# Adjacency product in three-way splits: 51 of 64 tiles split in 17 runs of three, one tile of seven runs copied by VectorE, and the h2 products one run later

### What is the reference?

```python
h = jnp.maximum(_layernorm(x, axis=-1), 0.0)        # x: 8192 x 128
x = x + ((1.0 - 0.1) * (adj @ h) + 0.1 * L0_gnn_h)  # adj: 8192 x 8192, float32
```

### What was edited?

The 13 unsplit tiles have a list of their own, and the 51 others form 17 runs of three (`chunk` in the code), each of three neighbouring tiles, which may lie in two units. An unsplit tile stands ahead of 13 of the runs. In seven runs ScalarE writes `a1` of two tiles only, and VectorE copies the third from `lead`. TensorE does the `a2` products of a run behind the `a1` products of the next run, and they, counted by `a2_used`, now free the units. As the number of runs is odd, the loops are written out for two blocks, with the slots exchanged. In block 0 the first 39 tiles are multiplied unsplit, and the split begins at run 10.

```diff
-SPLIT = (3, 3)
+WIDE = 3
+PLAIN = (0, 4, 8, 12, 19, 32, 33, 34, 38, 42, 49, 53, 57)
+SPLIT = tuple(k for k in range(64) if k not in PLAIN)
+CHUNKS = len(SPLIT) // WIDE
+PLAIN_AHEAD = (1, 1, 1, 1, 0, 1, 1, 1, 0, 1, 1, 1, 0, 1, 1, 1, 0)
+COPIED = (2, 4, 6, 8, 10, 12, 14)
...
+            def wait_for_room(i, u):
+                j, v = (i, u - RING) if u >= RING else (i - 1, u + UNITS - RING)
+                if isinstance(j, int) and j == 0 and (v + 1) * TILES_U <= PLAIN_FIRST:
+                    sp.wait_ge(unit_used, v + 1)
+                else:
+                    sp.wait_ge(a2_used, chunk(j, last_chunk(v)) + 1)
...
+            def leading_products(i, odd, c, first):
+
+                pe.wait_ge(a1_ready, chunk(i, c) + 1)
+                for t in (1, 2, 0):
+                    if t == 0 and c in COPIED:
+                        pe.wait_ge(a1_copied, copies(i, c) + 1)
+                    mm = nc.tensor.matmul(small[:, :], h1_sb[:, c * WIDE + t, :], a1_sb[:, slot(odd, c), t, :],
+                                          start=(first and t == 1), stop=False)
                 mm.then_inc(a1_used, 1)
...
+            def whole_block(i, odd):
+
+                for c in range(CHUNKS):
+                    if c == 0:
+                        pe.wait_ge(large_taken, i)
+                    for p in plains_ahead(c):
+                        plain_product(i, p)
+                    cross_products(i, odd, c)
+                    if c == 0:
+                        pe.wait_ge(out_ready, i)
+                    leading_products(i, odd, c, c == 0)
+                    if c > 0:
+                        trailing_products(i, odd, c - 1)
+                trailing_products(i, odd, CHUNKS - 1)
...
+                nc.scalar.activation(lead_of(s), adj_of(c), ACT.Copy, scale=BELOW).then_inc(lead_ready, 1)
+                if reused(i, c):
+                    act.wait_ge(a1_used, n - SLOTS + 1)
+                    act.wait_ge(a2_pool, n - SLOTS + 1)
+                t0 = 1 if c in COPIED else 0
+                nc.scalar.activation(a1_sb[:, s, t0:WIDE, :], adj_of(c, t0), ACT.Copy,
+                                     scale=BELOW).then_inc(a1_ready, 1)
...
+            def trailing_parts(i, odd, c):
+
+                s, n = slot(odd, c), chunk(i, c)
+                dve.wait_ge(lead_ready, n + 1)
+                if reused(i, c):
+                    dve.wait_ge(d_used, n - SLOTS + 1)
+                nc.vector.scalar_tensor_tensor(d_sb[:, s, :, :], lead_of(s).bitcast(F32), 1.0 + 1.0 / HALF, adj_of(c),
+                                               ALU.mult, ALU.subtract).then_inc(d_ready, 1)
+                if c in COPIED:
+                    if reused(i, c):
+                        dve.wait_ge(a1_used, n - SLOTS + 1)
+                    nc.vector.tensor_copy(a1_sb[:, s, 0:1, :], lead_of(s, 0, 1).bitcast(F32)).then_inc(a1_copied, 1)
+                if reused(i, c):
+                    dve.wait_ge(a2_used, n - SLOTS + 1)
+                nc.vector.tensor_tensor(a2_sb[:, s, 0:1, :], adj_of(c, 0, 1), lead_of(s, 0, 1).bitcast(F32),
+                                        ALU.subtract).then_inc(a2_dve, 1)
```

More of the change, by code:

```diff
@@ L33 @@
 TILES_U = 4
-SPLIT = (3, 3)
-TILES_G = TILES_U * len(SPLIT)
-SPLIT_G = sum(SPLIT)
+TILES_G = 8
+WIDE = 3
+RING = 8
+X_RING = 4
+PLAIN = (0, 4, 8, 12, 19, 32, 33, 34, 38, 42, 49, 53, 57)
+SPLIT = tuple(k for k in range(64) if k not in PLAIN)
+CHUNKS = len(SPLIT) // WIDE
+PLAIN_AHEAD = (1, 1, 1, 1, 0, 1, 1, 1, 0, 1, 1, 1, 0, 1, 1, 1, 0)
 FIRST = 10
-RING = 8
-EARLY = 5
-X_RING = 4
+COPIED = (2, 4, 6, 8, 10, 12, 14)
+EARLY_AT = (0, 6, 12, 19, 27, 0, 7, 13)
+EARLY = 31
+BASE_AT = (11, 13)
 SLOTS = 2
@@ L44, with first_tile, plains_ahead, last_chunk @@
 BELOW = 1.0 - 2.0 ** -13
+def first_tile(c):
+    return SPLIT[c * WIDE]
+def plains_ahead(c):
+    return range(sum(PLAIN_AHEAD[:c]), sum(PLAIN_AHEAD[:c + 1]))
+def last_chunk(u):
+    return max(min(c for c in range(CHUNKS) if k in SPLIT[c * WIDE:(c + 1) * WIDE] or
+                   k in [PLAIN[p] for n in range(c + 1) for p in plains_ahead(n)])
+               for k in range(u * TILES_U, (u + 1) * TILES_U))
 def gnn_layer(nc, adj_t, x_t, h_t, out_t):
@@ L52, in gnn_layer, with chunk, slot, reused @@
     LAPS = UNITS // RING
[L53 to L61, removed]
+    N_SPLIT = len(SPLIT)
+    SPLIT_AT = [sum(k < g * TILES_G for k in SPLIT) for g in range(GROUPS + 1)]
+    PLAIN_FIRST = first_tile(FIRST)
+    assert F == P and UNITS * TILES_U == KT == len(PLAIN) + N_SPLIT and BLOCKS * BT == KT and UNITS % RING == 0
+    assert TILES_G == 2 * TILES_U == 2 * BT and BLOCKS % 2 == 0 and N_SPLIT == CHUNKS * WIDE
+    assert all(first_tile(c) + 2 == SPLIT[c * WIDE + 2] for c in range(CHUNKS)) and sum(PLAIN_AHEAD) == len(PLAIN)
+    assert all(first_tile(c) // (RING * TILES_U) == (first_tile(c) + 2) // (RING * TILES_U) for c in range(CHUNKS))
+    def chunk(i, c):
+        return (i - 1) * CHUNKS + (CHUNKS - FIRST + c)
+    def slot(odd, c):
+        return (c + odd + FIRST) % SLOTS
+    def reused(i, c):
+        return not (isinstance(i, int) and i == 0 and c < FIRST + SLOTS)
+    def copies(i, c):
+        before = sum(n < c for n in COPIED)
+        late = sum(n >= FIRST for n in COPIED)
+        if isinstance(i, int) and i == 0:
+            return before - (len(COPIED) - late)
+        return late + (i - 1) * len(COPIED) + before
+    def unit_landed(i, u):
+        return i * (16 * LAPS) + 16 * (u // RING + 1)
     with ExitStack() as ctx:
@@ L70, in gnn_layer @@
         x_sb = sb("x_sb", [P, X_RING * TILES_G, P])
[L71 to L79, removed]
+        plain_h = sb("plain_h", [P, len(PLAIN), F])
+        h1_sb = sb("h1_sb", [P, N_SPLIT, F], F32R)
+        h2_sb = sb("h2_sb", [P, N_SPLIT, F], F32R)
+        e_sb = sb("e_sb", [P, N_SPLIT, F], F32R)
+        adj_sb = sb("adj_sb", [P, RING * TILES_U, BM])
+        early_h = sb("early_h", [P, EARLY, F])
+        a1_sb = sb("a1_sb", [P, SLOTS, WIDE, BM], F32R)
+        a2_sb = sb("a2_sb", [P, SLOTS, WIDE, BM], F32R)
+        d_sb = sb("d_sb", [P, SLOTS, WIDE, BM], F32R)
         base_sb = sb("base_sb", [P, BM])
@@ L99, in gnn_layer, with unsplit, group_of, unsplit_of @@
         small = ctx.enter_context(nc.psum_tensor("small", [P, BM], F32))
-        lead = ctx.enter_context(nc.psum_tensor("lead", [P, SLOTS * N_SPLIT, BM], F32R))
+        lead = ctx.enter_context(nc.psum_tensor("lead", [P, SLOTS * WIDE, BM], F32R))
         def rows(g, k):
-            return lead[:, g % ROWS * 2 + k // BT, k % BT * F:(k % BT + 1) * F].bitcast(F32)
+            return lead[:, (g + 1) % ROWS * 2 + k // BT, k % BT * F:(k % BT + 1) * F].bitcast(F32)
+        def unsplit(k):
+            if k in PLAIN:
+                return plain_h[:, PLAIN.index(k), :]
+            g = k // TILES_G
+            return early_h[:, EARLY_AT[g] + SPLIT.index(k) - SPLIT_AT[g], :]
+        def group_of(part, g):
+            return part[:, SPLIT_AT[g]:SPLIT_AT[g + 1], :]
+        def unsplit_of(g):
+            return early_h[:, EARLY_AT[g]:EARLY_AT[g] + SPLIT_AT[g + 1] - SPLIT_AT[g], :]
+        def adj_of(c, t0=0, t1=WIDE):
+            at = first_tile(c) % (RING * TILES_U)
+            return adj_sb[:, at + t0:at + t1, :]
+        def lead_of(s, t0=0, t1=WIDE):
+            return lead[:, s * WIDE + t0:s * WIDE + t1, :]
         begin_loaded = sem("begin_loaded")
@@ L128, in gnn_layer @@
         a2_pool = sem("a2_pool")
+        a2_used = sem("a2_used")
         d_ready = sem("d_ready")
@@ L174, in load_block_unit @@
                     load_base(i, group, half)
-            with sp.Fori(0, BLOCKS // 2 - 1) as pair:
+            for u in range(UNITS):
+                load_block_unit(1, u, 0, 1)
+            with sp.Fori(1, BLOCKS // 2) as pair:
+                for u in range(UNITS):
+                    load_block_unit(pair * 2, u, pair, 0)
                 for u in range(UNITS):
                     load_block_unit(pair * 2 + 1, u, pair, 1)
[L179 to L182, removed]
             store(BLOCKS)
@@ L195, in scaled_cross_h @@
                 pool.wait_ge(e_ready, g + 1)
-                part = e_sb[:, g * SPLIT_G:(g + 1) * SPLIT_G, :]
+                part = group_of(e_sb, g)
                 nc.gpsimd.tensor_scalar(part, part.bitcast(F32), HALF, 1.0, ALU.mult, ALU.mult).then_inc(h_split, 1)
[L199 to L206, removed]
-                    pool.wait_ge(base_loaded, i * 32 + 32)
[L208 to L216, removed]
+            def trailing_parts(i, odd, c):
+                s, n = slot(odd, c), chunk(i, c)
+                base_at = BASE_AT[isinstance(i, int) and i == 0]
+                if c == base_at:
+                    pool.wait_ge(base_loaded, i * 32 + 32)
+                pool.wait_ge(a1_ready, n + 1)
+                if reused(i, c):
+                    pool.wait_ge(a2_used, n - SLOTS + 1)
+                nc.gpsimd.tensor_tensor(a2_sb[:, s, 1:WIDE, :], adj_of(c, 1),
```

(180 more changed lines are left out.)

39 lines of the change are left out of this document (11 added, 28 removed).

### What did one profiled run look like?

How to read it: one execution, slowest core, us unless ns; L and a number is a source line. 1 busy time by engine, 2 the same in 40 slices (tenths; PEclk the granted TensorE clock), 3 DMA queues, 4 the chain that set the end, 5 groups by cost and what they waited for, 6 DMA issues and landing times.

```text
span 779.8 us, 10651 instructions
## 1 busy us (share of the span) xinstructions
PE 772.5 (99%) x2878; PEld 534.4 (69%) x2878; DVE 634.8 (81%) x703; ACT 728.1 (93%) x574; POOL 628.0 (81%) x292
## 2 busy tenths in 40 slices
PE   8999999999999999999999999999999999999998
PEld 5556677676676776767767667677676776766765
DVE  6988878888888878788787887878878788788885
ACT  4899999999999999999999999999999999999995
POOL 0249898888888888888888989888898888989886
PEclk9999999999999999999999999999999999999999
DMA  8999999999999999999999999999999999999980
GB/s 351 418 419 412 388 374 356 404 349 391 364 361 395 349 383 371 368 384 345 405 363 377 369 355 393 365 391 357 366 381 363 392 355 383 353 356 407 367 343 13
DMA packets 45113, 285.32 MB, mean 366 GB/s; under 512 B 5041, under 2 KB 5041, under 8 KB 12337
## 3 DMA queue, kind: packets, MB, share of 16 engines
q1 hardware_dynamic: 45072, 285.23, 94.4%
q10 hardware_dynamic: 32, 0.00, 0.0%
HBM read 281.02 MB, written 4.19 MB: 366 GB/s over the span
## 4 chain that ended last, share of the span: by engine, by line
PE 92%; DVE 4%; ACT 2%; DMA 1%; issue 0%; SPq 0%; POOL 0%; DVEq 0%; POOLq 0%; ACTq 0%
PE large L266 27%; PE large L273 22%; PE small L290 22%; PE small L281 22%; DMA x_sb<-x_t 1%; DVE stats L407 1%; DVE e_sb L475 1%; DVE h_sb L469 1%; ACT a_sb L386 1%; ACT lead L381 1%; ACT early_h L346 0%; POOL a_sb L211 0%; DVE square L438 0%; DVE gap L415 0%; DVE var L426 0%
## 5 line engine op out<-in xcount | busy, mean ns | idle before, releaser
L211 POOL TENSOR_TENSOR a_sb<-adj_sb,a_sb 128x1024 fp32r<-128x1024 f32 x246 | 591.3, 2407 | 103.8 <-ACT a_sb L386 101.9
L522 DVE SCALAR_TENSOR_TENSOR d_sb<-lead,adj_sb 128x1536 fp32r<-128x1536 f32 x246 | 431.8, 1755 | 119.5 <-ACT lead L381 119.5
L386 ACT ACTIVATE a_sb<-adj_sb 128x1536 fp32r<-128x1536 f32 x246 | 366.0, 1488 | 28.6 <-PE small L281 0.6
L381 ACT ACTIVATE lead<-adj_sb 128x1536 fp32r<-128x1536 f32 x246 | 353.2, 1436 | 0.3 <-DVE a_sb L526 0.3
L273 PE MATMUL large<-d_sb,e_sb 128*128 128x512 f32 x738 | 311.8, 531 | 0.2 <-DVE d_sb L522 0.2
L266 PE MATMUL large<-adj_sb,plain_h 128*128 128x512 f32 x492 | 250.8, 591 | 0.0
L273 PEld LDWEIGHTS large<-d_sb,e_sb 128*128 128x128 f32 x738 | 138.7, 188 | 130.8 <-issue 117.8
L290 PE MATMUL small<-a_sb,h_sb 128*128 128x512 f32 x738 | 210.2, 393 | 0.3 <-POOL a_sb L211 0.2
L281 PE MATMUL small<-a_sb,h_sb 128*128 128x512 f32 x738 | 209.7, 392 | 0.0
L526 DVE TENSOR_TENSOR a_sb<-adj_sb,lead 128x512 fp32r<-128x512 f32 x246 | 166.5, 677 | 0.0
L290 PEld LDWEIGHTS small<-a_sb,h_sb 128*128 128x128 f32 x738 | 138.5, 188 | 33.0 <-issue 1.1
(11 more groups left out here) (29 smaller groups left out, 93.4 us busy)
## 6 DMA issues: line engine op xcount, KB each, us to landing
adj_sb<-adj_t SPq DMA_DIRECT2D x256, 1024.0 KB, 6.1
base_sb<-h_t SPq DMA_DIRECT2D x16, 256.0 KB, 5.7
xrow_sb<-x_t SPq DMA_DIRECT2D x16, 256.0 KB, 5.9
out_t<-out_sb SPq DMA_DIRECT2D x16, 256.0 KB, 5.6
x_sb<-x_t SPq DMA_DIRECT2D x7, 512.0 KB, 13.4
x_sb<-x_t SPq DMA_DIRECT2D x2, 256.0 KB, 3.0
touch<-adj_t ACTq DMA_DIRECT2D x1, 0.2 KB, 2.5
```

The costliest lines, as they stand in the source:

```text
L211: nc.gpsimd.tensor_tensor(a2_sb[:, s, 1:N_SPLIT, :], adj_sb[:, u % RING, 1:N_SPLIT, :], a1_sb[:, s, 1:N_SPLIT, :].bitcast(F32), ALU.subtra ...
L381: nc.scalar.activation(lead[:, s * N_SPLIT:(s + 1) * N_SPLIT, :], adj_sb[:, u % RING, 0:N_SPLIT, :], ACT.Copy, scale=BELOW).then_inc(lead_ ...
L386: nc.scalar.activation(a1_sb[:, s, :, :], adj_sb[:, u % RING, 0:N_SPLIT, :], ACT.Copy, scale=BELOW).then_inc(a1_ready, 1)
L522: nc.vector.scalar_tensor_tensor(d_sb[:, s, :, :], a1, 1.0 + 1.0 / HALF, a[:, 0:N_SPLIT, :], ALU.mult, ALU.subtract).then_inc(d_ready, 1)
```

### What were the times without the change?

| | before |
|---|---|
| time, median of 3 runs | 781.42 us (780.79 to 781.89) |
| the profiled execution's own time | 781.82 us |
| its span | 779.8 us |
| TensorE busy | 772.5 us, 99% |
| ScalarE busy | 728.1 us, 93% |
| VectorE busy | 634.8 us, 81% |
| GpSimd busy | 628.0 us, 81% |
| chain that ended last | TensorE 92% |
| granted TensorE clock | 1.00 |
| DMA | 366 GB/s over the span |

### Faster or slower?

The edit cost 3.0% of the run time.

The changed kernel takes 804.24 us (median of 4 runs, 803.88 to 806.63) against 781.48 us: 1.030 times the time before, 95% interval 1.028 to 1.032. It is slower by 22.8 us. The profiled execution took 803.88 us with a span of 801.5 us.

What follows compares the result with a forecast made beforehand. TensorE was taken as the bound: 781.4 - 15 x 0.5 + 2.6 (block 0) + 2 (block boundaries) = 778.5, put at 778 us as some boundaries may be free. The range was 774 to 783 us.

Steps and rivals of the forecast that it cites:

- TensorE's gain of 0.5 us a block: Turning three tiles of each of 16 blocks from unsplit to split takes 0.5 us off a block, 8 us in all.
- The helpers' load: With a 17th run per block, ScalarE needs 43.4 us and VectorE 44.6, so both fit TensorE's 46.6 on average.
- The block boundary: At each boundary VectorE's chain takes about 4.0 us against TensorE's 3.8: 0.1 to 0.2 us in 15 blocks, 2 us.
- Block 0: VectorE's late `d` paces TensorE, so block 1 starts at about 72 instead of 69.2 us: 2.6 us lost, 0.5 not won.
- The other side: VectorE, 96% filled, held by later h2 products, stalls TensorE 0.5 us or more every block: 784 us; chance of slower 0.19.

Runs made afterwards that it cites:

- run 12: Not a follow-up experiment: one of a block's 17 groups of three split tiles in the changed kernel; in block 0 its `d` comes 2.93 us after TensorE wanted it.
- run 16: Not a follow-up experiment: one of a block's 17 groups of three split tiles; in the changed kernel its h2 products start 0.3 us late, at 410.67 us.
- run 14: Not a follow-up experiment: one of a block's 17 groups of three split tiles in the changed kernel, among the seven where VectorE copies one tile of `a1`.
- run 2: Not a follow-up experiment: one of a block's 17 groups of three split tiles in the changed kernel, the first listed of the seven with a copied tile.
- run 15: Not a follow-up experiment: one of a block's 17 groups of three split tiles; in the changed kernel its `a1` on ScalarE waits 1.22 us for GpSimd.

### Why was the prediction wrong?

The prediction was 778 us, within 774 to 783, and the kernel took 804.2 us.

A run is three split tiles. For each run ScalarE writes `lead` and `a1`, VectorE `d` and one tile of `a2`, GpSimd two tiles of `a2`; TensorE does the products with `d`, with `a1` and, as the h2 products, with `a2`.

**The main cause** is that TensorE does the h2 products a run later. They free the slots of `a2`, and everything that writes `a2` is tied to them: GpSimd, and behind GpSimd ScalarE; and VectorE's first subtraction of a block, behind which stands the large sum that TensorE awaits. This order alone, put into the kernel before, made it 15.2 us slower (796.8 us); taken out of the changed kernel, it gave 12.2 us back (792.0 us). With the large sum moved ahead of that subtraction as well, the changed kernel took 782.8 us: the two orders hold 21.5 of the 22.8 us.

**TensorE's gain of 0.5 us a block: right for TensorE's own work.** With the h2 products in their own run and the large sum ahead of the first `a2`, the block took 46.93 us against 47.15, and 0.35 us of that is a stall before the h2 products of run 12, which await GpSimd. Without the stall it is the 46.6 us that the prediction added up. An unsplit tile takes 0.86 us and one product of a split tile 0.23 us, and a split tile needs three. The Trainium skill, "FP8 and Floating Point Precision", section "TensorE Precision Notes", has true FP32 at four passes; the trace comes near that, with 0.86 / 0.23 = 3.7.

**The helpers' load (ScalarE, VectorE and GpSimd): right in size, but no ground for calm.** The prediction had both VectorE and ScalarE fit into TensorE's 46.6 us on average. The copy was priced at 0.60 us and its successor starts 0.60 us after it. VectorE was 93% busy in the variant that took 782.8 us, so behind block 0 its load does not hold TensorE. The Trainium skill, "VectorE: DVE Perf Modes", section "Why PSUM operands drop a tier", has an operation with a PSUM operand at the 1x rate for fp32. The trace is in line with that: the copy of 512 elements from PSUM takes 681 ns, no less than the subtraction of as many, 683 ns. Leaving the copies out made the kernel 7.3 us slower (799.3 against 792.0 us, both with the h2 products in their own run), as ScalarE then ran at 96%. A sum of work that fits on average says nothing of when each piece may start, and there the step "both still fit" was taken too far.

**The block boundary: here the prediction failed.** It gave 0.1 to 0.2 us a block: VectorE's first subtraction of `a2`, both sums and the next `d`, 4.0 us after the h2 products, against the 3.8 us until TensorE needs that `d`. The block lost about 1.8 us, about ten times as much. Two things were left out. (It also priced the large sum at 0.74 us, which is the idle time ahead of the small one; the sum takes 0.68 us.)

- TensorE's first unsplit tile of a block awaits the large sum, and that sum stands behind the first subtraction of `a2`. The prediction set only the end of the row, the second `d`, against TensorE, and not the large sum on the way. In the changed kernel the tile waited 0.71 us; with the large sum moved ahead of the subtraction alone, the kernel took 796.4 us, 7.9 us less.
- GpSimd starts a subtraction only when the h2 products of the run two before are done, so it can't make up for the 1.9 us that it spends on the base in each block. ScalarE then waited 1.22 us for it, had no slack to regain that, and the `d` of run 16 and of run 0 came late. Its late last subtraction also held up TensorE's last h2 products by 0.3 us. With GpSimd's work on the base cut to 8 of 512 columns, and the order as changed, the kernel took 794.9 us, 9.4 us less.

**A part that is not the order.** With the h2 products back in their own run, still 0.56 us a block were lost at the boundary, where the first unsplit tile awaited the large sum. Moving the large sum ahead there gave 9.2 us (792.0 to 782.8 us), about 0.6 us a block. Why the sum is later than in the kernel before is read from the schedule and was not tried: run 16 has no unsplit tile ahead, so TensorE is through with it 0.86 us sooner, while ScalarE has no copied tile between run 14 and run 2 of the next block.

**Block 0: right mechanism, too small a size.** The prediction had run 12's `d` at 58 us after TensorE wanted it at 54, and block 1 starting 2.8 us late. TensorE waited 2.93 us for that `d`, at 59.05 us, and block 1 started at 74.04 instead of 69.17 us, 4.9 us late. One term left out is the layer norm: VectorE's first `d` came at 49.12 us instead of 47.41, 1.7 us later, behind a last group whose shift came 1.7 us later too (44.43 against 42.74 us). Which of the regrouped tiles or stricter waits of the layer norm makes that was not tried. The other is the end of block 0, where the h2 products of the last run waited 1.03 us more, for VectorE's `a2`. Little of this loss is the order's: with the h2 products in their own run the first large sum came at 72.95 instead of 73.10 us, and at 71.38 us when the copies were left out too.

**The other side, as named:** it had VectorE held by the late h2 products, 784 us. The mechanism exists, but part of it runs through GpSimd and ScalarE, and the order costs 12 to 15 us.

In the end the variant with the h2 products in their own run and the large sum moved ahead took 782.8 us, 1.0012 times the kernel before: 15 blocks win 3.4 us (46.94 against 47.17 us), and block 0 gives 4.0 back (the first large sum at 71.71 instead of 67.68 us).

### What carries over to other kernels?

When a consumer moves later, list each buffer that it frees and follow each writer of that buffer through what stands behind it in its own engine's order; the last wait may be two engines further. A helper that starts on a release has no slack to make up for side work, however low its busy share, so check the period with the rare work in it (a sum per block, a base) and the place where two short runs meet, not the average. And a reordering should be tried alone: here it was the costly part. Without it the copies saved 7.3 us, and with the large sum moved ahead too, 15 blocks took 3.4 us less than before, which block 0 took back.

### What did the runs show that was not expected?

With the h2 products late, GpSimd is tied so tightly to TensorE that most of the work taken off it comes back as waiting: between 80 and 780 us it waited 76.4 us for the h2 products in the changed kernel and 95.9 us with 1.9 us a block less to do. The releaser that the trace names can be the wrong one where two end within 0.1 us: in the changed kernel the `d` at 409.23 us, that of run 0 of a block, is put down to a product that ended at 409.17, while the `lead` it needs ended at 409.11, and the product that it needs, that of run 15, ended at 406.5.
